# Projections moved inside attention, pair by pair, and ternary weights by two comparisons

## The edit

Stage A now normalizes all 16 tiles and keeps the transposed result of all 2,048 rows; it projects only the first head pair's queries and keys and the first quarter of the values. The order of attention becomes head pair, chunk, key tile. Between its groups TensorE projects the next pair's queries and keys and, for pairs 0 to 5, an eighth of the values, in matmuls of 256 columns; all go through two PSUM banks. VectorE makes the rotation and now the squares as well. The output projection needs all pairs of a row, so 8 of its 32 halves run within the last pair and 24 beside the first chunk of the MLP. Weight sums: 32 tiles of the gate matrix during attention (16 each by VectorE and ScalarE), 64 tiles of the other two by ScalarE in stage C. W1 is loaded after the last projection, W2 mostly after attention. The value bias is added after attention instead of by a matmul. A ternary tile is made as (w > m/2) - (w < -m/2), with m the clipped mean. In stage A the normalization moves from VectorE to ScalarE, gamma and beta from ScalarE to VectorE.

```diff
-    b_groups = [(c, hp, kt) for c in range(4) for hp in range(8) for kt in range(4 * c + 3)]
...
+    b_groups = [(p, c, kt) for p in range(NPAIR) for c in range(4) for kt in range(4 * c + 3)]
...
+    STEPS = dict(qk=8, v=8, nm=2, bc=1, tn=1, wo=9, x2=1)
+    COST = dict(qk=1.0, v=0.5, nm=1.0, bc=0.5, tn=1.0, wo=1.0, x2=2.0)
...
+    def first_jobs(c):
+        out = [("qk", 0, c, 0), ("v", 0, 4 * c)] + ([("nm", c - 1)] if c else []) + [("qk", 0, c, 1), ("v", 0, 4 * c + 1)]
+        return out + ([("bc", c - 1)] if c else []) + [("v", 0, 4 * c + 2), ("v", 0, 4 * c + 3)]
...
+    for _i in range(16):
+        dve_order.append((6.6 + 15 * _i, ("wm", 2 * _i)))
+        act_order.append((10.1 + 15 * _i, ("wm", 2 * _i + 1)))
+        if _i < 15:
+            sp_order.append((8.1 + 15 * _i, ("wml", 2 * _i + 2)))
+            sp_order.append((12.1 + 15 * _i, ("wml", 2 * _i + 3)))
...
+    def stream(p):
+        out = []
+        if p < 7:
+            for c in range(4):
+                prev = 4 * (p + 1) + c - 1
+                out += [("qk", p + 1, c, 0), ("nm", prev), ("qk", p + 1, c, 1), ("bc", prev)]
+                if p < 6:
+                    out += [("v", p // 2 + 1, 8 * (p % 2) + 2 * c + i) for i in range(2)]
+            return [(key, 0) for key in out]
+        out = [(("nm", 31), 0), (("bc", 31), 2)]
+        for t in range(4):
+            out += [(("wo", 2 * t), 6), (("wo", 2 * t + 1), 6)]
+            if t:
+                out.append((("x2", t - 1), 6))
+        return out + [(("x2", 3), 34)]
...
+            _w = [2.2 if _k in (0, 3, 10, 21) else 1.0 for _k in range(36)]
+            if _p == 7:
+                _w = [0.0 if _k in (3, 4, 5) else 2.2 if _k in (10, 21) else 1.0 for _k in range(34)] + [0.0, 0.0]
+            _allow = _done = 0.0
+        if _n + 2 < NG:
+            pe_order.append(("sc", _n + 2))
+        if _n:
+            pe_order.append(("va", _n - 1))
+        if _i == 2 and _u:
+            issue_whole(("tn", _u - 1), _n + 0.4)
+        _allow += _total * _w[_g] / sum(_w)
+        while _queue and _queue[0][2] <= _g and (_done + COST[_queue[0][0][0]] <= _allow + 0.51 or _g == 35):
+            _key, _s, _e = _queue.pop(0)
+            _done += COST[_key[0]]
+            if _s == 0:
+                begin(_key)
+            pe_order.append(("st", _key, _s))
...
+    tail = [(1.0, ("tn", 31))]
+    for _i in range(12):
+        _t = 4 + _i
+        tail += [(1.1 + 2.25 * _i, ("wo", 2 * _t)), (2.2 + 2.25 * _i, ("wo", 2 * _t + 1)), (min(2.25 * _i + 4.3, 31.5), ("x2", _t))]
...
+        for _i in range((0, 24, 24, 12)[_c]):
...
+        def pj_take(key):
+            j = jno[key]
+            if j >= 2:
+                pe.wait_ge(pj_rel[j % 2], j // 2)
+            return j % 2
...
+        def a_rope_of(p, c, half):
+            u, b = 4 * p + c, full(("qk", p, c, half))
+            if p == 0 and half == 0:
+                v.wait_ge(a_nsin, c + 1)
+            if u and half == 0:
+                v.wait_ge(a_rope, u)
+            c0 = c * 1536 + 512 - 512 * half
+            v.scalar_tensor_tensor(s_tr[half][:].rearrange("p (a n) -> p a n", a=2),
+                                   p_pj[b][:].unsqueeze(1).to_broadcast([128, 2, 512]),
+                                   s_bqk[:, 2 * p + half:2 * p + half + 1],
+                                   s_cs[:, c0:c0 + 1024].rearrange("p (a n) -> p a n", a=2),
+                                   ALU.add, ALU.mult).then_inc(pj_rel[b], 1)
+            if half == 0:
+                return
+            for h in range(2):
+                wait_rel(("qk", p, c, h))
+            if u >= 2:
+                v.wait_ge(rp_st[u % 2], 32 * (u // 2))
+            v.tensor_add(s_rope[u % 2][:], s_tr[0][:], s_tr[1][:]).then_inc(a_rope, 1)
+            v.wait_ge(a_rope, u + 1)
+            if u:
+                full(("nm", u - 1))
+            v.tensor_mul(s_sq[:], s_rope[u % 2][:], s_rope[u % 2][:]).then_inc(a_sq, 1)
...
-            chained(v.tensor_scalar(ws[:], ws[:], s_wcol[:, 3 + w:4 + w], MAGIC, ALU.mult, ALU.add))
-            chained(v.tensor_scalar(ws[:], ws[:], MAGIC - 1.0, MAGIC + 1.0, ALU.max, ALU.min))
-            v.tensor_scalar(s_wq8[n % 4][:], ws[:], MAGIC, None, ALU.subtract,
-                            saturate=False).then_inc(q_3, 1)
+            chained(v.tensor_scalar(out[:], ws[:], s_whalf[:, 2 * w + 1:2 * w + 2], None, ALU.is_lt,
+                                    saturate=False))
+            v.scalar_tensor_tensor(out[:], ws[:], s_whalf[:, 2 * w:2 * w + 1], out[:], ALU.is_gt,
+                                   ALU.subtract, saturate=False).then_inc(q_3, 1)
...
+            for i, part in enumerate((0.5, -0.5)):
+                dv.inc(v.tensor_scalar(s_whalf[:, 2 * w + i:2 * w + i + 1], s_tiny[:, 5:6], part, None, ALU.mult))
...
+        def wu_load(j):
             if j >= 2:
-                a.wait_ge(wd_red, j - 1)
-            a.dma_start(out=s_wmc[j % 2][:], in_=wtile(2, 12 + j)).then_inc(wd_ld[j % 2], 16)
-        def wd_tile(j):
-            a.wait_ge(wd_ld[j % 2], 16 * (j // 2 + 1))
+                a.wait_ge(wu_red, j - 1)
+            a.dma_start(out=s_wmc[j % 2][:], in_=wtile(1 + j // 32, j % 32)).then_inc(wu_ld[j % 2], 16)
+        def wu_tile(j):
+            a.wait_ge(wu_ld[j % 2], 16 * (j // 2 + 1))
             a.activation(s_wmc[j % 2][:], s_wmc[j % 2][:], AF.Abs,
-                         accum_out=s_wac[:, WM_B + j:WM_B + 1 + j]).then_inc(wd_red, 1)
-            if j + 2 < 20:
-                wd_load(j + 2)
+                         accum_out=s_wac[:, 32 + j:33 + j]).then_inc(wu_red, 1)
+            if j + 2 < 64:
+                wu_load(j + 2)
...
+        sums = iter(range(64))
+        up_sums = (range(4, 32, 2), range(2, 32, 3), range(2, 14, 2), ())
...
+            for _ in range((18, 16, 0, 0)[c]):
+                wu_tile(next(sums))
...
         def w1_load(i):
+            g.wait_ge(a_rope, min(29 + i, 32))
...
+        g.wait_ge(b_st, NG)
         w2_load(7)
+        w2_load(0)
         for kind, i in c_order:
             if kind == "half" and i % 2:
+                b_pow(i // 2)
+                b_x01_of(i // 2)
+                if i % 8 == 7:
+                    w2_load(i // 8)
                 if i == 31:
-                    g.wait_ge(b_wo, 32)
-                    w1_load(6)
-                    w1_load(7)
-                b_pow(i // 2)
+                    w2_load(4)
+                    w2_load(5)
```

More of the change, by code:

```diff
@@ L33, in inc, with _qk_order @@
         return self.n
[L36 to L45, removed]
+def _qk_order():
+    return np.array([(j // 2) * DM + (2 * p + j % 2) * HD + half * 32 + f
+                     for p in range(NPAIR) for half in range(2) for f in range(32) for j in range(4)])
 def _host_consts():
@@ L119, in build_program @@
     s_hm = sb("g_hm", [128, 4]); s_onesf = sb("c_onesf", [128, 128]); s_wac = sb("c_wac", [128, 96])
+    s_whalf = sb("g_whalf", [128, 8])
     s_negh = sb("g_negh", [128, 16])
[L123 to L132, removed]
@@ L165, in build_program @@
[L165 to L171, removed]
+    s_mask = sb("a_mask", [128, 128], BF16)
+    s_identf = sb("a_identf", [32, 32], F32)
+    s_ind = sb("a_ind", [128, 32], BF16)
@@ new lines, in build_program, with at @@
+    s_bsrc = sb("a_bsrc", [128, 16], F32)
+    s_bhml = sb("a_bhml", [128, 48], BF16)
+    s_nmx = sb("a_nmx", [32, 32], F32)
+    s_b16 = sb("a_b16", [128, 2], F32)
+    s_bneg = sb("a_bneg", [128, 32], F32)
+    s_rc = sb("b_rc", [128, 8], F32)
+    KB = 1024
+    R_W1, R_W2 = 0, 64 * KB
+    R_V = 128 * KB
+    R_D = R_V + NT * VW * 2
+    def at(offset, name, shape, dtype=F32):
+        with ExitStack() as st:
+            if offset:
+                sb(f"pad_{name}", [128, offset // 2], BF16, st)
+            return sb(name, shape, dtype, st)
@@ L200, in build_program @@
[L200 to L204, removed]
+    stA = ExitStack()
+    ps("p_gap0", [128, 1024], F32, stA)
+    p_tx = [ps(f"p_tx{i}", [128, 1024], BF16, stA) for i in range(2)]
+    ps("p_gap1", [128, 1024], F32, stA)
+    p_tb = [ps(f"p_tb{i}", [128, 1024], BF16, stA) for i in range(2)]
@@ L360, in b_parts @@
+    for _n, (_p, _c, _kt) in enumerate(b_groups):
+        b_last[4 * _p + _c] = _n
+        b_first.setdefault(4 * _p + _c, _n)
     def b_parts(c, kt):
@@ new lines, in build_program, with begin, after @@
+    jobs, jno = [], {}
+    STEPS = dict(qk=8, v=8, nm=2, bc=1, tn=1, wo=9, x2=1)
+    COST = dict(qk=1.0, v=0.5, nm=1.0, bc=0.5, tn=1.0, wo=1.0, x2=2.0)
+    pe_order, dve_order, act_order, pool_order, sp_order = [], [], [], [], []
+    def begin(key):
+        jno[key] = len(jobs)
+        jobs.append(key)
+    def after(key, when):
+        kind = key[0]
+        if kind == "qk":
+            u = 4 * key[1] + key[2]
+            dve_order.append((when, ("rope",) + key[1:]))
+            if key[3]:
+                sp_order.append((when + 0.6, ("rst", u)))
+                sp_order.append((when + 4.6, ("kql", u)))
```

(198 more changed lines are left out.)

1299 lines of the change are left out of this document (528 added, 771 removed).

## The computation

```python
# x: 8 x 2048 x 1024 f32; 16 heads of 64; inner width 4096
def attn_block(x):
    q, k, v = heads(layer_norm(x, ln1_g, ln1_b) @ Wqkv + bqkv)
    q, k = rope(q), rope(k)
    a = softmax(causal(q @ k.T / 8)) @ v
    x = x + a @ Wo + bo
    h = layer_norm(x, ln2_g, ln2_b)
    return x + gelu(h @ W1 + b1) @ W2 + b2
def act_quant(x):      # per row
    s = 127 / max(abs(x)); return clip(round(x * s), -128, 127) / s
def weight_quant(w):   # one mean per matrix
    s = 1 / max(mean(abs(w)), 1e-5); return clip(round(w * s), -1, 1) / s
def bitlinear(x, w): return act_quant(x) @ weight_quant(w).T
def ffn(x): return bitlinear(silu(bitlinear(x, w_gate)) * bitlinear(x, w_up), w_down)
x = layernorm(x + attn_block(x))
x = layernorm(x + ffn(x))
```

## Baseline

| | before |
|---|---|
| median of the runs | 1799.83 us (lowest 1798.27) |
| profiled execution: span of its slowest core | 1781.0 us |
| spans of the 8 cores in it | 1769.9 to 1781.0 us |
| granted TensorE clock, mean of each core | 0.979 to 0.982 |
| busy: TensorE matmuls | 1651.2 us, 93% |
| busy: VectorE | 1047.7 us, 59% |
| busy: ScalarE | 695.2 us, 39% |
| busy: GpSimd | 225.4 us, 13% |
| data moved | 246.73 MB, mean 139 GB/s |

### Profiler output for the unedited kernel

One profiled execution on the slowest core, in us unless ns is written; L12 is line 12 of the kernel. 1 busy time (PEld: TensorE's weight loads), 2 busy tenths in 40 slices (PEclk: granted clock), 3 DMA queues, 4 the chain that ended last, 5 costly groups with the idle time before them and its releaser, 6 DMA issues.

```text
span 1781.0 us, 29956 instructions; the slowest of 8 cores (1769.9 to 1781.0 us)
## 1 busy us (share of the span) xinstructions
PE 1651.2 (93%) x10156; PEld 781.9 (44%) x10156; DVE 1047.7 (59%) x1702; ACT 695.2 (39%) x916; POOL 225.4 (13%) x339
## 2 busy tenths in 40 slices
PE   3799978888888999998999999999999999999997
PEld 1344433344444444443444444444444444444443
DVE  4657755766545667778878756344444444444443
ACT  3446756789989232520402202222222222222221
POOL 2000023422212111121222210000000000000000
PEclk9899989999999999999999999999999999999999
DMA  9748787654576589885775783000000011100000
GB/s 187 171 162 253 227 192 172 171 164 163 166 161 185 169 222 325 254 285 176 216 250 169 237 280 148 1 30 30 30 30 30 30 33 36 36 33 31 24 28 32
DMA packets 82166, 246.73 MB, mean 139 GB/s; under 512 B 10713, under 2 KB 27225, under 8 KB 79074
## 3 DMA queue, kind: packets, MB, share of 16 engines
q1 hardware_dynamic: 61874, 163.01, 29.5%
q0 software_dynamic: 14384, 58.73, 13.3%
q10 hardware_dynamic: 5760, 23.07, 3.8%
HBM read 216.44 MB, written 53.50 MB: 152 GB/s over the span
## 4 chain that ended last, share of the span: by engine, by line
PE 66%; DVE 12%; DMA 9%; issue 6%; ACT 4%; SPq 1%; DVEq 1%; POOL 0%; ACTq 0%; POOLq 0%
PE p_d L755 12%; PE p_g L742 12%; PE p_u L742 12%; PE p_h L649 10%; PE p_mlp L719 6%; ACT b_pt L1223 4%; PE p_ac L556 3%; PE p_st L529 2%; PE p_trd L435 2%; PE p_hj L461 2%; DMA scr_b<-a_bhml 2%; PE p_hj L479 1%; DVE a_tr L845 1%; PE p_mi L599 1%; DMA c_wst<-wgt 1%
## 5 line engine op out<-in xcount | busy, mean ns | idle before, releaser
L1223 ACT ACTIVATE b_pt<-p_st,a_bneg 128x1024 bf16<-128x1024 f32 (+1 forms) x288 | 286.8, 1075 | 51.1 <-PE p_st L529 48.6
L1097 DVE SCALAR_TENSOR_TENSOR d_h<-p_u,g_dcu,d_sg 128x512 f32<-128x512 f32 x128 | 95.9, 749 | 332.2 <-PE p_u L742 317.5
L742 PE MATMUL p_g<-d_wg,d_xqt 128*128 128x512 fp8e4 x1024 | 241.9, 379 | 3.2 <-DVE d_h L1097 1.8
L742 PE MATMUL p_u<-d_wu,d_xqt 128*128 128x512 fp8e4 x1024 | 241.9, 379 | 0.0
L649 PE MATMUL p_h<-c_xn2t,c_w1b 128*128 128x512 bf16 x1024 | 227.8, 384 | 7.2 <-DVE g_wcol L1016 7.1
L755 PE MATMUL p_d<-d_wd,d_hqt 128*128 128x512 fp8e4 x1024 | 231.1, 379 | 0.9 <-ACT d_hqt L1281 0.9
L719 PE MATMUL p_mlp<-c_w2b,c_h1t 128*128 128x512 bf16 x1024 | 225.5, 381 | 0.0
L1309 ACT ACTIVATE d_sg<-p_g,g_dcg 128x512 f32<-128x512 f32 x128 | 88.2, 689 | 310.8 <-PE p_g L742 310.8
L1255 ACT ACTIVATE c_h1t<-p_h,c_cols 128x512 bf16<-128x512 f32 x128 | 88.1, 688 | 273.6 <-PE p_h L649 269.3
L649 PEld LDWEIGHTS p_h<-c_xn2t,c_w1b 128*128 128x128 bf16 x1024 | 100.8, 99 | 129.6 <-issue 14.2
L719 PEld LDWEIGHTS p_mlp<-c_w2b,c_h1t 128*128 128x128 bf16 x1024 | 100.6, 98 | 121.8 <-issue 2.2
(11 more groups left out here) (146 smaller groups left out, 1661.4 us busy)
## 6 DMA issues: line engine op xcount, KB each, us to landing
a_wst<-wgt SPq DMA_DIRECT2D x32, 512.0 KB, 5.1
a_wst<-wut SPq DMA_DIRECT2D x32, 512.0 KB, 5.8
c_wst<-wgt SPq DMA_DIRECT2D x32, 512.0 KB, 6.2
c_wst<-wut SPq DMA_DIRECT2D x32, 512.0 KB, 5.3
c_wst<-wdt SPq DMA_DIRECT2D x32, 512.0 KB, 5.3
scr_w<-c_wq POOLq DMA_DIRECT2D x96, 128.0 KB, 5.0
c_wmc<-wdt ACTq DMA_DIRECT2D x20, 512.0 KB, 6.9
b_xt<-x SPq DMA_DIRECT2D x16, 512.0 KB, 5.1
```

The source lines that it names most:

```text
L742: mm = pe.matmul(p[n % 2][:], s_xqt[t % 2][:, k * 128:(k + 1) * 128], w8[:, k * INNER + oc * 512:k * INNER + (oc + 1) * 512], start=(k == ...
L1097: v.scalar_tensor_tensor(h[:, oc * 512:(oc + 1) * 512], p_u[n % 2][:], s_dcu[:, t:t + 1], s_sg[n % 2][:], ALU.mult, ALU.mult).then_inc(d_h, 1)
L1223: a.activation(s_pt[n % 4][:].rearrange("p (s q) -> p s q", s=2)[:, :, lo:512], p_st[n % 2][:].rearrange("p (s q) -> p s q", s=2)[:, :, lo ...
```

## Expected

ScalarE was taken to pace the old attention, TensorE the new. Attention's earlier end -96, output projections +32, waits +30, scale wait -7: -41 us; the clock may give 10 more. Forecast 1748 us, range 1705 to 1785.

## On the chip

Slower: a run takes 16.2% more time than it did.

| | before | after |
|---|---|---|
| median of the runs | 1799.05 us | 2084.32 us |
| ratio | | 1.162, 95% interval 1.155 to 1.169 |
| span of the profiled execution | 1781.0 us | 2082.9 us |
| mean granted TensorE clock of the cores | 0.979 to 0.982 | 0.908 to 0.919 |
| busy: TensorE / VectorE | 1651.2 / 1047.7 us | 1730.7 / 1058.5 us |

Slower by 16%, with nearly the same bytes and the same busy time on VectorE and ScalarE; TensorE is busy 80 us more and GpSimd 65 us more. An execution in which the cores of a die, or of both, show a lower granted clock takes longer (the kernel after once 2213.37 us, with one die at 0.81 to 0.82 instead of 0.91), and the ratio and all that follows leave such executions out. Beside the experiments the kernel before took 1781 to 1802 us.

What follows compares the result with a forecast made beforehand.

Steps and rivals of the forecast that it cites:

- about 405 us: New attention loop: 234 us kept from the old loop, plus matmuls of 99, 42, 14 and 16 us; 71 more than before.
- The clock was expected to help by 10 us: Whole kernel: the TensorE clock, no longer at 0.82 early, may give 10 us more.
- about 80 us: Before attention: normalization, x and the first pair's projections, 14 MB at 176 GB/s.
- 167 were forecast: Before attention: some 167 us go from the 247 us in which the old kernel projects.
- 55 us more were forecast: MLP and ternary stage: 32 us for sixteen more output projections, 30 us of waits, less 7 us for the scale wait.
- the 30 us charged for all waits: First two MLP chunks: about 104 MB counted, 370 GB/s, where the old stage moved 279; 30 us of waits charged.
- The 7 us wait for a scale: Ternary weights: the old kernel's wait of 7 us for the scale goes.
- The ternary comparisons as neutral: Ternary weights on VectorE: three passes near 0.73 us become one of those and one near 1.2 us; no time change.
- the last stage as unchanged: Last stage, the ternary feed-forward: no change in time.
- ScalarE was no limit after the change: New attention: ScalarE's 288 exponentials and 16 sums need at most 343 us, covered by TensorE's about 405.
- ScalarE set the pace of the old attention: Old attention: ScalarE sets the pace, busy 58.22 of 60 us, while TensorE shows 53.35.
- The risk that was named: Attention: VectorE's rotary bursts delay normalizations and buffer releases, transfers starve ScalarE's sums and activations: 1815 us; slower 0.06.

## Looking back

### Why the prediction was wrong

- **Main cause of the loss: inside attention TensorE stops for VectorE to free a projection bank, and its clock falls with it.** Attention went from 336.5 to 580.4 us: +244, beside +143 in stage C and -85 in stage A, which make the 302 us by which the profiled span grew. All projection jobs pass through two PSUM banks that VectorE empties in its own fixed order, and the scores and values stand behind them on TensorE. With the rotation left out for seven of eight head pairs, and every matmul kept, attention took 478 us: TensorE's idle time fell from about 127 to 78 us, the granted clock rose from 0.84 to 0.96, and that took another 52 us off the same matmuls (busy about 452 to 400). With the same jobs merely reordered attention took 535 us. The layout of attention in PSUM takes 16 KB a partition: the scores two tiles of 4 KB, the accumulators two of 2 KB, the projections two of 2 KB. The Trainium skill, "PSUM — Partial Sum Buffer", section "Specifications (TRN2)", gives 8 banks of 2 KiB per partition, which this layout fills; no run here tests that limit.
- **The failed step: the attention loop was summed as busy time with nothing for waits.** The prediction added the old loop's busy time and the matmuls moved in, and took "about 405 us" as the length of the loop. As a sum of TensorE's work that was about right: with the rotation left out the same matmuls were busy for 399.5 us at clock 0.96. (The old loop's own share was put at 297 us, from one window's busy share; over the whole stage it was 285.) As a length it was wrong by 175 us: about 127 us without work, and 48 us of busy time above the sum, at a clock of 0.84. Leaving the rotation out won back 102 of the 175. The rest goes with the 78 us that TensorE still idled, 53 us of them waits on VectorE's shorter holds and other work, 19 us on GpSimd's masks. The old loop had 52 us of such idle time with its own jobs. The projections had six banks in the old stage A and shared two with all other side jobs in attention, so the new loop should have been given more idle time, not none.
- **The clock was expected to help by 10 us; it cost.** The granted clock was 0.84 in attention and 0.92 to 0.93 in stage C. These are means over stretches at the two levels of 1.2 and 2.4 GHz: windows of 4 us in attention read from 0.50 (328 to 332 us) to 1.00 (340 to 360 us). It's a consequence of thin work: with every score matmul issued twice, 640 more, the clock in attention rose to 0.92 and the whole kernel took only 6 to 8 us more. The Trainium skill, "TensorE: Matmul & The Clock Gate", section "A second HAM failure mode: psum-queue depth-cycling", describes a kernel whose matmul groups go round PSUM banks, idle briefly between groups, and swing between half and full clock. The trace agrees with it: clock 0.84, with single waits on the rotation of 2.2 us at most.
- **Stage A: "about 80 us" from bytes over bandwidth; it took 162.** The transfers weren't the limit: DMA share 0.34. Each tile's chain over VectorE, GpSimd, ScalarE and TensorE stood behind the projections and rotations of the chunk before in the fixed orders. With those projections placed after all 16 tiles the tiles ended at 73 us and attention began at 117 us. So the 80 us nearly fit the tiles, whose transfers kept the DMA share at 0.75 to 1.00 until 60 us in that run; the 44 us that the engines then need for the first pair's projections were in the sum only as bytes, and the interleaving cost 45 more. The saving was 85 us where 167 were forecast.
- **Stage C: 55 us more were forecast (32 of moved work, 30 of waits, 7 saved); it was 143 on the slowest core.** The 16 output projections moved in are real work. The waits were mis-sized: 82 to 96 us without TensorE work instead of some 10. With the loads and sums of the up and down weights left out the stage took 32 to 53 us less by core, 41 in the mean. That is more than the 30 us charged for all waits, although 20 of those 64 sums had stood in this stage before too. The 7 us wait for a scale is gone, but TensorE waits 39 us for weight totals: twice it stops in the middle of a chunk for a total whose partial sum VectorE forms behind ten ternary tiles, and 34 us of it stay without the sums. The rest of the stage's loss wasn't split further by a run; a TensorE clock of 0.92 is part of it.
- **The ternary comparisons as neutral and the last stage as unchanged were right, and ScalarE was no limit after the change:** 320 of 580 us busy. The comparisons alone in the kernel before gave 1778 to 1791 us against 1781 to 1802 us; the last stage took 714.1 us against 714.5. That ScalarE set the pace of the old attention holds for the window it was read from (58 of 60 us busy); over the whole old stage ScalarE was busy 287 and TensorE 285 of 337 us, and no run tests which was the limit.
- **The risk that was named was in the main what happened**: rotary bursts of three microseconds that delay buffer releases. Its second half, sums on ScalarE that starve for transfers and delay the activations, cost less: the loads and sums together some 41 us. The clock was not part of it. It was priced at 15 us over the kernel before; the kernel came out 285 us over.

### What to carry to other kernels

When a stage that waits on an engine's evacuations is moved into another stage's fixed order, its waits come along and now stop both; sum the work, and then walk one period job by job with the banks it needs, the time each is held, and what stands between a hold and the next use. With two banks a tiny job after a slow evacuation was a costly neighbour here; a longer neighbour gained 39 to 46 us and a quicker release 102. Idle TensorE time is paid twice where it also takes the clock, and adding cheap matmuls tells in one run whether it does.

### What the runs showed of the hardware

- **More work, nearly no more time.** 640 more matmuls, some 65 us of work at full clock, cost 1 to 20 us in attention by core, 12 in the mean: clock 0.92 instead of 0.84.
- **A little less waiting, much less time.** Reordered jobs took 15 us off TensorE's idle time on one core, yet attention fell by 46 us there, and the larger part came off the same matmuls with the clock (0.91 instead of 0.85). That the waits are spread otherwise is a likely reason, but no run shows it.
- **The clock column read 1.00 early in a run while matmuls ran at half speed.** In the kernel after, the windows of 5 us up to 35 us read 1.00, but the first eight projection matmuls, from 31.4 us, took 3.21 us; with the projections behind the tiles the second eight took 1.89. First the kernel after, then that one:

```profile
31.42 3.21 PE L526 MATMUL p_pj<-a_xnt,a_wqk 128*128 128x512 bf16 x8 [2.81 <-DVEq L847]
```

```profile
78.74 1.89 PE L521 MATMUL p_pj<-a_xnt,a_wqk 128*128 128x512 bf16 x8 [1.48 <-DVE a_tr L851]
```

The transposes of the tiles took 311 ns at the median in both, where the kernel before, mostly at full clock, had 219. Ahead of the first change in the records the durations are the better witness.
